# Four-layer graph network on one core: edges sorted into rows of four of one destination, counts taken inside the convolutions

## The chip, the cores and the metric

One core of a Trainium2 chip runs the whole program in a single launch. The metric is device microseconds (us) of that core. The runs of the kernel before gave a median of 10,698.41 us (3 runs, 10,681.92 to 10,779.56). TensorE is called PE here, VectorE DVE, ScalarE ACT, GpSimd POOL and SyncE SP.

## The reference

A graph of N = 3,125 nodes with 64 features and E = 100,000 edges (`src`, `dst`, 32 attributes each; sorted by `dst`, which is denser at low numbers). Four networks run one after the other, each followed by a residual sum and a layer norm:

```python
# L0: three transformer convolutions (heads 2, 2, 1) with edge attributes
kj = k[src] + e;  vj = v[src] + e            # e = eattr @ We
alpha = sum(q[dst] * kj) / sqrt(C)
a = softmax of alpha over the edges of one dst
out = segment_sum(a * vj, dst) + x @ Ws + bs
# L1: five GAT layers (four with gelu), edges plus a self loop at each node
logit = leaky_relu(al[src] + ar[dst]); out = segment_sum(softmax(logit) * h[src], dst) + b
# L2: one GAT layer without self loops, then elu
# L3: eight-head attention in which segments are the src nodes
```

## The kernel before, in words

Nodes are cut in NB = 25 blocks of 128 (NS = 3,200 with padding). Each stage is a `phase`: a block in which every engine has its own program, ended by a barrier of all engines.

1. `group_edges` sorts the edges by block of `src` and by block of `dst`: DVE counts and ranks with operations over all 782 columns of the 128 x 782 edge tile, then POOL writes each column of the `src` order into the HBM table `edges_by_src` with one indirect DMA of 128 records (L314, 782 of them). A block's edges fill groups of 512 (`GROUPS` = 220 groups in all, the last of them empty for this graph, filled with records whose row index is 0).
2. `count_edges` walks the 220 groups by `src`. ACT and DVE build one-hot rows of 3,200 columns (L941, L969, L974), PE multiplies them (L914), DVE adds them to a running total (L953), and a finished 128 x 3,200 block goes to HBM as `edge_counts`, with a bf16 mask `edges_absent` beside it. POOL meanwhile scatters the `dst` order (L830, 782 indirect DMAs of 144-byte records).
3. Three convolutions. `project` makes the q, k, v and skip rows. `attend` walks the 220 groups by `dst` in a ring of four buffers: SP loads records (L552, L554) and the block's q rows, POOL gathers 4 x 128 rows of k and v (L575), PE turns the one-hot matrix of each 128 edges, spreads q and the running maximum, and sums; DVE forms keys, logits, maxima and weights; ACT builds 8 candidate tiles (L678) and takes two exponentials (L685, L691). In ACT's program the order for one step is `neg`, `hot_t`, `attr_t`, candidates, `ex`, `att`, then the store of the history row. DVE's `wval` (L718) of one step needs the `att` that ACT made in the step before. Then 25 indirect DMAs fetch the last row of each block.
4. The dense part: six `gat_layer` calls. Each loads 25 masks and 25 count blocks, DVE does two passes of 3,200 columns for each of 25 blocks (`pair_up` L1217 and the weighting L1229) after 25 passes over the masks (L1189). For the five layers with self loops POOL adds the identity to each count block (L1102).
5. The eight-head stage: `project` and `attend` over the 220 groups by `src`, then the output layer.

The order of work is the order in which each engine's program is written; engines meet only at semaphore waits, and every engine works its own list strictly from top to bottom.

## Time and profile before

| | us |
|---|---|
| profiled execution | 10,696.86 |
| its span | 10,695.0 |
| median of the runs | 10,698.41 |
| PE busy in the span | 7,322.4 (68%) |
| DVE busy | 7,904.1 (74%) |
| ACT busy | 5,082.2 (48%) |
| POOL busy | 5,415.5 (51%) |
| mean HBM traffic | 87 GB/s |

Busy shares are averages over stages with different limits, so the stages are to be read one by one: a stage's length, what each engine was busy in it, and how long a group took. The chain that ended last covers only the last 12 us (barriers cut it), so the stage table below does that work. A duration in a timeline is that of one instruction; two instructions of one engine that do not depend on each other overlap a little.

### The profile page before, as it was taken

What the parts mean: (1) busy time and instruction counts of PE and PEld (TensorE: products, weight loads), DVE (VectorE), ACT (ScalarE), POOL (GpSimd) and SP (SyncE); (2) the same over time, 40 slices, a digit from 0 to 9 for tenths busy, and PEclk for the clock granted to TensorE, in tenths of its full rate; (3) what the DMA queues carried; (4) which work ended last, traced back from release to release, by engine and by line L of the source; (5) the groups of instructions that cost most, each with busy time, mean ns of one, the idle gap of its engine ahead of it and who ended that gap; (6) DMA issues with size and microseconds to landing.
All of it is one profiled execution on the core that took longest, in us unless ns stands there. A gap on an engine that the chain in (4) does not pass through costs nothing. (4 is left out here: it accounts for less than half of the span.)

```text
span 10695.0 us, 175247 instructions
## 1 busy us (share of the span) xinstructions
PE 7322.4 (68%) x42329; PEld 5780.1 (54%) x42329; DVE 7904.1 (74%) x15626; ACT 5082.2 (48%) x10272; POOL 5415.5 (51%) x5350
## 2 busy tenths in 40 slices
PE   0000277777769999789998799974446644699996
PEld 0000133333338888678888688862222222499996
DVE  6400388889868888678887588868889998676665
ACT  0000277777757777467776355542223322354443
POOL 1777777770007666466665577751001100276664
PEclk9999988889978988788888688877778877765565
DMA  8990122221114444544445344455445454332234
GB/s 316 47 7 2 23 54 61 63 60 36 30 38 72 72 71 70 43 75 71 70 71 59 62 78 78 78 52 205 170 180 188 178 206 176 106 64 59 58 61 39
DMA packets 1654568, 922.32 MB, mean 86 GB/s; under 512 B 1513266, under 2 KB 1540610, under 8 KB 1628866
## 3 DMA queue, kind: packets, MB, share of 16 engines
q1 hardware_dynamic: 1344738, 497.17, 23.9%
q0 software_dynamic: 168608, 270.73, 15.0%
q10 hardware_dynamic: 141120, 153.24, 4.2%
q8 instruction: 41, 0.67, 0.0%
q14 instruction: 61, 0.50, 0.0%
HBM read 720.83 MB, written 212.52 MB: 87 GB/s over the span
## 5 line engine op out<-in xcount | busy, mean ns | idle before, releaser
L575 POOL DMA_INDIRECT got<-table_conv,rec x2640 | 2582.5, 978 | 2054.3 <-DMA attr<-edges_by_dst 1044.3
L914 PE MATMUL ps_edges<-hot_src,hot_dst 128*128 128x400 f16 x7040 | 1361.6, 358 | 1450.1 <-ACT hot_src L974 1427.3
L914 PEld LDWEIGHTS ps_edges<-hot_src,hot_dst 128*128 128x128 f16 x7040 | 719.9, 104 | 2091.6 <-issue 1284.6
L678 ACT ACTIVATE cand<-neg,logit 128x128 f32<-128x128 f32 x4400 | 1354.9, 390 | 146.6 <-DVE logit L742 134.6
L575 POOL DMA_INDIRECT got<-table_heads,rec x880 | 872.5, 991 | 849.5 <-DMA rec<-edges_by_src 591.6
L644 PEld LDWEIGHTS ps_max<-group_max,hot_t 128*128 128x128 f32 x7040 | 1006.3, 217 | 454.3 <-DVE group_max L757 442.1
L644 PE MATMUL ps_max<-group_max,hot_t 128*128 128x2 f32 (+1 forms) x7040 | 1023.4, 267 | 255.2 <-DVE group_max L757 254.9
L600 PE MATMUL ps_q<-node_q,hot_t 128*128 128x64 f32 x7040 | 1166.4, 319 | 1.4 <-ACT hot_t L663 1.4
L629 PE MATMUL ps_sum<-wval,hot 128*128 128x66 f32 (+2 forms) x7040 | 1094.2, 310 | 4.2 <-DVE wval L718 4.1
L629 PEld LDWEIGHTS ps_sum<-wval,hot 128*128 128x128 f32 x7040 | 1088.7, 236 | 5.5 <-DVE wval L718 5.4
L600 PEld LDWEIGHTS ps_q<-node_q,hot_t 128*128 128x128 f32 x7040 | 1060.3, 230 | 3.3 <-ACT hot_t L663 2.2
L1138 PE MATMUL ps_dense<-pair,table_nodes 128*65 128x512 f32 (+1 forms) x2100 | 849.9, 558 | 267.3 <-DVE pair L1229 267.3
L953 DVE SCALAR_TENSOR_TENSOR total<-total,keep_src,ps_edges 128x800 f32<-128x800 f32 x880 | 880.5, 1047 | 201.4 <-PE ps_edges L914 200.9
L830 POOL DMA_INDIRECT edges_by_dst<-send,slots_dst x782 | 898.0, 1148 | 240.8 <-issue 238.0
L314 POOL DMA_INDIRECT edges_by_src<-meta,pos_i x782 | 766.7, 980 | 458.3 <-issue 238.1
L609 PE MATMUL ps_cand<-ident,cand 128*128 128x128 f32 x5280 | 961.6, 333 | 5.2 <-ACT cand L678 5.2
L1102 POOL TENSOR_TENSOR count<-count,ident 128x128 f32<-128x128 f32 x125 | 172.6, 1381 | 1478.1 <-DMA count<-edge_counts 1478.1
L658 ACT ACTIVATE neg<-hot,minus_big 128x512 f32<-128x512 f32 x880 | 636.2, 723 | 595.4 <-DVE hot L710 589.0
L663 ACT ACTIVATE hot_t<-ps_hot 128x512 f32<-128x512 f32 x880 | 525.4, 597 | 741.1 <-PE ps_hot L616 719.2
L969 ACT ACTIVATE distance<-column,ends 128x3200 f32<-128x3200 f16 x220 | 652.0, 2964 | 409.0 <-issue 374.4
L757 DVE TENSOR_REDUCE group_max<-ps_cand 128x2 f32<-128x1024 f32 (+1 forms) x880 | 834.9, 949 | 1.3 <-PE ps_cand L609 1.2
L609 PEld LDWEIGHTS ps_cand<-ident,cand 128*128 128x128 f32 x5280 | 807.2, 186 | 8.0 <-ACT cand L678 6.1
(207 smaller groups left out, 12066.4 us busy)
## 6 DMA issues: line engine op xcount, KB each, us to landing
count<-edge_counts SPq DMA_DIRECT2D x150, 1600.0 KB
pair<-edges_absent SPq DMA_DIRECT2D x150, 800.0 KB
attr<-edges_by_dst SPq DMA_DIRECT2D x660, 64.0 KB
got<-table_conv,rec POOLq DMA_INDIRECT x2640
edge_counts<-zero ACTq DMA_DIRECT2D x25, 1600.0 KB
edge_counts<-total ACTq DMA_DIRECT2D x25, 1600.0 KB
node_q<-table_q SPq DMA_DIRECT2D x880, 32.0 KB
edges_absent<-all_absent ACTq DMA_DIRECT2D x25, 800.0 KB
```

Of the source, the lines that this page charges most:

```text
L314: pool.indirect_dma_start(first.table, bass.IndirectOffsetOnAxis(ap=slots[0][0:taking_part(c), c:c + 1], axis=0), metas[0][0:taking_part(c ...
L575: pool.indirect_dma_start(got[:, slot, t, :], None, table, bass.IndirectOffsetOnAxis(ap=rec[:, slot, t, 0:1].bitcast(I32), axis=0),).then_ ...
L600: m = pe.matmul(q_both[sl % 2][:, t, :], hot_t[:, sl, t, :], node_q[:, sl, :], start=True, stop=True)
L609: m = pe.transpose(ps_cand[:, h, t, :], cand[:, h, t, :], st.ident[:, :])
L629: m = pe.matmul(ps_sum[:, sl % 2, 0:VW], hot[:, sl, t, :], wval[:, sl % 2, t, :], start=t == 0, stop=t == G - 1)
L644: m = pe.matmul(ps_max[:, t, :], hot_t[:, sl, t, :], group_max[:, :], start=True, stop=True)
L678: m = act.activation(cand[:, h, t, :], neg[:, par, t, :], ACT.Identity, bias=bias)
L757: dve.tensor_reduce(group_max[:, :], ps_cand[:, :, :, :].rearrange("p m g e -> p m (g e)"), AX.X, ALU.max).then_inc(s["group_max_ready"], 1)
L830: pool.indirect_dma_start(table, bass.IndirectOffsetOnAxis(ap=slots[0:rows, at:at + 1], axis=0), send[0:rows, n % 3, c, :], None).then_inc ...
L914: m = pe.matmul(ps[:, 2 * c + h, 0:COLS], hot_dst[:, par, t, :], hot_src[:, par, t, at:at + COLS], start=t == 0, stop=t == G - 1)
L953: dve.scalar_tensor_tensor(total[:, par, at].rearrange("p (h c) -> p h c", h=2), total[:, 1 - par, at].rearrange("p (h c) -> p h c", h=2), ...
L1138: m = pe.matmul(dn.ps[0:D + 1, c, 0:n], st.table[:, b, 0:D + 1], dn.pair[:, b % SLOTS, 512 * c:512 * c + n], start=b == 0, stop=b == NB - 1)
```

## The change

- **Rows of four.** The `dst` order is now by node: a row holds 4 edges of one destination, a group 128 rows, and `ROWGROUPS` = 240 groups take the place of 220. Empty slots carry row index 0 and a large negative third field, which becomes part of the logit.
- **`sort_edges`** takes the place of `group_edges` and `count_edges`. After a counting pass (34 batches of one-hot matmuls) it goes through the 782 columns one at a time: PE turns the column's node numbers and one-hot rows, looks up how many slots of each node are taken, and updates that tile; ACT copies two results; DVE ranks and adds. When a batch of 23 columns is done, POOL scatters it (L333). The ranking by `src` is cut into pieces between the batches, and its records and slots are held in HBM.
- **`attend_rows`** does the convolutions. It builds one-hot tiles of 128 columns instead of 512, and does the `src` x `dst` counting for a third of the source columns in each convolution (widths 1,000, 1,000 and 1,200): DVE writes 2.5 one-hot rows of that width, ACT the other 1.5 (two Square, one Relu), PE multiplies them, DVE adds the result to a running snapshot, SP stores it for every group (`edge_totals`).
- **`turn_counts`** is a new phase before the dense layers: for 25 slabs it reads a 128-column slice of all blocks, takes differences of neighbouring snapshots, transposes them on PE and writes `edge_counts` (self loops included) and `edges_absent`.
- **The `src` scatter** (POOL, 782 indirect DMAs) runs in seven shares inside `turn_counts` and the six `gat_layer` calls. POOL's addition of the identity is gone; the layer without self loops subtracts it on DVE.

```diff
+ROWGROUPS = -(-((E + (G - 1) * N) // G + NB * (P - 1)) // P // RING) * RING
+THIRDS = ((0, 1000), (1000, 1000), (2000, 1200))
+SHARES = [range(0, 6), range(6, 11), range(11, 16), range(16, 21), range(21, 26), range(26, 30), range(30, 34)]
...
+            # sort_edges, PE, for c in range(EC + 1):
+                        if c >= 2:
+                            pe.wait_ge(ranked, c - 1)
+                        pe.transpose(ps_row[:, c % 2, 0:P], node[:, c:c + 1].broadcast_to([P, P]), st.ident[:, :]).then_inc(row_turned, 1)
...
+                        pe.matmul(ps_lo[:, c % 2, 0:P], hot_lo[:, n % 2, j, :], ident16[:, :], start=True, stop=True).then_inc(lo_turned, 1)
...
+                        pe.wait_ge(lo_ready, c)
+                        pe.wait_ge(snapped, c)
...
+                        pe.matmul(ps_look[:, (c - 1) % 2, 0:NB], lo_t[:, (c - 1) % 2, :], taken[:, (c - 1) % 2, :],
+                                  start=True, stop=True).then_inc(looked, 1)
+                        pe.matmul(ps_taken[:, 0:NB], st.ident[:, :], taken[:, (c - 1) % 2, :], start=True, stop=False)
+                        pe.matmul(ps_taken[:, 0:NB], hot_lo[:, n % 2, j, :], hot_hi[:, n % 2, j, :], start=False,
+                                  stop=True).then_inc(updated, 1)
+            # sort_edges, ACT
+                    act.wait_ge(updated, c + 1)
+                    act.activation(taken[:, c % 2, :], ps_taken[:, 0:NB], ACT.Identity).then_inc(snapped, 1)
...
+            # attend_rows, ACT, one step i
+                    if on(2):
+                        act.wait_ge(s["ex_in_ready"], g + 1)
+                        act.activation(ex[:, slot % 2, :], ex_in[:, slot % 2, :], ACT.Exp).then_inc(s["ex_ready"], 1)
+                    if on(1):
...
+                        act.activation(distance[:, half:half + width], column[:, :], ACT.Square, scale=-1.0,
+                                       bias=rec[:, sl, G - 1, 3:4]).then_inc(s["distance_ready"], 1)
+                        act.activation(distance[:, 0:half], column[:, width - half:width], ACT.Square, scale=-1.0,
+                                       bias=rec[:, sl, G - 2, 3:4]).then_inc(s["distance_ready"], 1)
...
+                        act.wait_ge(s["distance_ready"], 2 * g + 2)
+                        act.activation(hot_src[:, sl % 2, G - 2:G, :].rearrange("p t s -> p (t s)")[:, width - half:2 * width],
+                                       distance[:, :], ACT.Relu, scale=-1.0, bias=st.ones[:, 0:1]).then_inc(s["last_src_ready"], 1)
+                    if on(2):
+                        act.wait_ge(s["diff_ready"], g + 1)
...
+                        act.activation(wval[:, slot % 2, :, :, C], diff[:, slot % 2, :, :], ACT.Exp).then_inc(s["att_ready"], 1)
...
+            # attend_rows, DVE, one step i
+                    if on(3):
+                        g = i - 3
+                        dve.wait_ge(s["att_ready"], g + 1)
+                        dve.tensor_tensor(wval[:, three % 2, :, :, 0:C], ...
...
+            # turn_counts, SP
+            for b in range(NB + 1):
+                if b < NB:
+                    if b >= 2:
+                        sp.wait_ge(stepped, 2 * (b - 1))
+                    sp.dma_start(slab[b % 2], by_source[:, :, b * P:(b + 1) * P]).then_inc(slab_in[b % 2], 16)
+                if b >= 1:
+                    g = b - 1
+                    sp.wait_ge(looped, g + 1)
+                    sp.dma_start(edge_counts[g], whole_count[g % 2]).then_inc(kept[g % 2], 16)
+                    sp.dma_start(absent[g], gone[g % 2]).then_inc(gone_kept[g % 2], 16)
...
             # gat_layer, POOL
-            for b in range(NB if loops else 0):
-                pool.wait_ge(count_in[b % SLOTS], 16 * (b // SLOTS + 1))
-                own = dn.count[:, b % SLOTS, b * P:(b + 1) * P]
-                pool.tensor_tensor(own, own, st.ident[:, :], ALU.add).then_inc(looped, 1)
+            held.scatter(pool, batches, held_in)
```

ACT's program in the loop of a convolution, one step, before (`neg`, `hot_t`, `attr_t` and `cand` are the tiles of the group just loaded, `ex` and `att` the two exponentials):

```order
L658 ACTIVATE neg<-hot,minus_big 128x512
L663 ACTIVATE hot_t<-ps_hot 128x512
L668 ACTIVATE attr_t<-ps_attr 128x128
L678 ACTIVATE cand<-neg,logit 128x128 x8
L682 ISA
L685 ACTIVATE ex<-ex_in 128x4
L691 ACTIVATE att<-diff 128x8
```

And now, the same place in the first convolution (`distance` and `hot_src` are the one-hot rows of the count, the activation into `wval` is the exponential that was `att`):

```order
L1160 ACTIVATE turned<-ps_turn 128x256
L1162 ACTIVATE away<-ps_turn,big 128x128
L1171 ACTIVATE old<-sums,ex 128x33 x2
L1176 ACTIVATE ex<-ex_in 128x2
L1181 ACTIVATE distance<-column,rec 128x1000
L1183 ACTIVATE distance<-column,rec 128x500
L1187 ISA
L1188 ACTIVATE hot_src<-distance,ones 128x1500
L1195 ACTIVATE wval<-diff 128x8
```

The exponential of `ex` and that of the weights stood next to each other; three activations of 1,000, 500 and 1,500 columns now stand between them.

DVE's program in the same loop now, from the product that needs ACT's second exponential to `ex_in`, which ACT's first one needs (the ISA row of `offers` subtracts and takes a maximum over 128 columns, the one behind it reads the result out; the pair stands there once for each head):

```order
L1220 TENSOR_TENSOR wval<-wval,pairs 128x8x32
L1223 ISA
L1226 TENSOR_TENSOR snap<-snap,ps_count 128x1000
L1234 ISA offers,group_max<-ps_top,away 128x128
L1234 ISA group_max 128x1
...
L1243 TENSOR_TENSOR pairs<-got,ps_q 128x512
...
L1250 SCALAR_TENSOR_TENSOR run_max<-run_max,fresh_dst,group_max 128x2
L1257 TENSOR_TENSOR prod<-pairs,ps_q 128x256
L1265 SCALAR_TENSOR_TENSOR ex_in<-run_max,fresh_dst 128x2
```

Before, `wval` was followed by `key`, `vals`, `prod`, `logit`, the maximum and `run_max`; the addition to the snapshot of 1,000 columns is new between the two.

PE's program of one column in `sort_edges` (before, the sorting had only four matmuls of its own):

```order
L361 MATMUL ps_row<-ident,node 128x128
L365 MATMUL ps_lo<-ident_262,hot_lo 128x128
L372 MATMUL ps_look<-taken,lo_t 128x25
L374 MATMUL ps_taken<-taken,ident 128x25
L375 MATMUL ps_taken<-hot_hi,hot_lo 128x25
```

These five stand there 782 times, where POOL's scatter alone stood before.

## Rows read from the trace of the kernel before

**Rows 1.** Stages: start and end, length, busy by engine, clock, DMA share, GB/s.

```profile
60.00:222.00 162.00, 1.05 (x4) 0.93 (x4) 130.12 (x156) 0.00 (x0) 0.57 (x1) 1.00 1.00 405
222.00:1238.00 1016.00, 1.05 (x4) 0.93 (x4) 153.51 (x210) 0.00 (x0) 771.49 (x785) 1.00 0.75 31
1238.00:3110.00 1872.00, 1361.62 (x7040) 719.88 (x7040) 1653.63 (x1984) 1379.07 (x466) 920.91 (x814) 0.90 0.18 49
3110.00:4513.00 1403.00, 1233.17 (x8659) 1145.51 (x8660) 1133.71 (x3343) 918.53 (x2865) 885.48 (x905) 0.85 0.44 66
4513.00:5915.00 1402.00, 1231.05 (x8653) 1144.45 (x8651) 1130.15 (x3338) 917.98 (x2865) 889.38 (x905) 0.85 0.43 66
5915.00:7222.00 1307.00, 1140.37 (x7775) 1039.40 (x7775) 975.17 (x2903) 686.90 (x1987) 878.39 (x905) 0.83 0.47 71
7222.00:9232.00 2010.00, 1042.74 (x3020) 439.00 (x3021) 1783.04 (x744) 540.53 (x316) 172.58 (x125) 0.78 0.51 184
9232.00:10695.00 1463.00, 1311.36 (x7178) 1289.98 (x7176) 939.90 (x2940) 639.22 (x1772) 896.08 (x905) 0.60 0.33 57
```

**Rows 2.** Page, part 5: POOL's indirect DMAs: busy us, mean ns, idle before.

```profile
L575 POOL DMA_INDIRECT got<-table_conv,rec x2640 | 2582.5, 978 | 2054.3 <-DMA attr<-edges_by_dst 1044.3
L314 POOL DMA_INDIRECT edges_by_src<-meta,pos_i x782 | 766.7, 980 | 458.3 <-issue 238.1
```

**Rows 3.** Page, part 5: one-hot rows of 3,200 columns in the counting stage.

```profile
L941 DVE TENSOR_SCALAR hot_src<-column,ends 128x3200 f16<-128x3200 f16 x660 | 655.4, 1053 | 0.0
L969 ACT ACTIVATE distance<-column,ends 128x3200 f32<-128x3200 f16 x220 | 652.0, 2964 | 409.0 <-issue 374.4
```

**Rows 4.** Groups by line, first convolution, 3,500 to 4,400 us: ACT's shorter operations.

```profile
L658 ACT ACTIVATE neg<-hot,minus_big 128x512 f32<-128x512 f32 x157 | 113.6, 723 | 80.2 <-DVE hot L710 78.8 <-issue 0.6
L668 ACT ACTIVATE attr_t<-ps_attr 128x128 f32<-128x128 f32 x157 | 42.8, 272 | 0.0
L685 ACT ACTIVATE ex<-ex_in 128x4 f32<-128x4 f32 x157 | 30.1, 192 | 0.0
```

**Rows 5.** Timeline, first convolution: start us, duration us, engine, what.

```profile
3599.67 0.43 DVE L718 SCALAR_TENSOR_TENSOR wval<-att,vals 128x264 f32<-128x264 f32 x1
3600.02 0.42 DVE L736 TENSOR_TENSOR key<-got,ps_q 128x256 f32<-128x256 f32 x1
3603.34 0.22 DVE L768 SCALAR_TENSOR_TENSOR ex_in<-run_max,fresh_dst 128x2 f32<-128x2 f32 x1
3603.81 0.95 PE L644 MATMUL ps_max<-group_max,hot_t 128*128 128x2 f32 x8
...
4461.48 0.21 ACT L691 ACTIVATE att<-diff 128x8 f32<-128x8 f32 x1 [0.68 <-DVE diff L796]
4461.72 0.43 DVE L718 SCALAR_TENSOR_TENSOR wval<-att,vals 128x264 f32<-128x264 f32 x1 [0.27 <-ACT att L691]
```

**Rows 6.** Timeline near 5,810 us, the last groups of a convolution: SP's record loads.

```profile
5812.21 0.37 SPq L552 DMA_DIRECT2D rec<-edges_by_dst  x1
5820.69 0.37 SPq L552 DMA_DIRECT2D rec<-edges_by_dst  x1
```

**Rows 7.** Timeline of the sorting stage: two f32 matmuls (two records each) on a quiet PE.

```profile
113.04 0.62 PE L324 MATMUL ps_counts<-counts,later 128*128 128x25 f32 x2 [113.04 <-DVE rank L353]
113.49 0.60 PE L325 MATMUL ps_counts<-counts,ones 128*128 128x25 f32 x2
```

**Rows 8.** Groups by line, whole span: DVE's work on 782 columns.

```profile
L371 DVE TENSOR_TENSOR_SCAN rank<-mask,base,zero 128x782 f32<-128x782 int32 x50 | 92.3, 1847 | 6.1
L368 DVE TENSOR_SCALAR mask<-blk,iota_f 128x782 int32<-128x782 f32 x50 | 35.9, 719 | 19.7 <-DVE pos L374 19.2 <-DVE base L365 0.5
```

**Rows 9.** As rows 1, for 11 us in which only two table stores ran.

```profile
3160.00:3171.00 11.00, 0.00 (x0) 0.00 (x0) 0.00 (x0) 0.00 (x0) 0.00 (x0) 0.50 1.19 221
```

**Rows 10.** DVE's first dense pass: layers with self loops, then the one without.

```profile
L1217 DVE SCALAR_TENSOR_TENSOR pair<-u_row,al,v_row x125: 3536/3737/3823, 7349.8 to 8850.2; 128x3200 f32<-128x3200 f32 x125
...
L1217 DVE SCALAR_TENSOR_TENSOR pair<-u_row,al,v_row x25: 3545/3553/3565, 9014.0 to 9177.1; 128x3200 f32<-128x3200 f32 x25
```

More of the change, by code:

```diff
@@ L214, in taking_part, with sort_edges @@
     return P if c < EC - 1 else REST
-class Sort:
-    def __init__(self, key, row, eattr, table, graph):
-        self.key, self.row, self.eattr, self.table, self.graph = key, row, eattr, table, graph
-        self.width = table.shape[1]
-def group_edges(nc, st, first, second, scattered, zeroed_counts, absent, slots_held, raw):
-    sorts = (first, second)
-    starts = EC // SC
-    pairs = starts // 2
-    tiles = GROUPS * G
+def sort_edges(nc, st, w, records_dst, by_dst, records_src, by_src, held_records, held_slots, scattered):
+    F16 = mybir.dt.float16
     fills = 16
-    assert EC % (2 * SC) == 0 and REST < P and tiles % fills == 0
+    batches = EC // SC
+    COUNTING = -(-NB // 4)
+    assert COUNTING + 2 <= batches - NB and EC % SC == 0 and REST < P and (ROWGROUPS * G) % fills == 0 and (GROUPS * G) % fills == 0
     with ExitStack() as ctx:
@@ new lines, in _ @@
+                for n in range(batches):
+                    hots(n, False)
+                dve.wait_ge(hist, batches)
+                chain.step(dve.tensor_scalar(small[0][:, :], ps_count[:, 0, 0:NB], float(G - 1), None, ALU.add))
+                chain.step(dve.tensor_scalar(small[1][:, :], small[0][:, :], G.bit_length() - 1, None, ALU.logical_shift_right))
+                dve.tensor_copy(nrow[:, :], small[1][:, :]).then_inc(rows_counted, 1)
+                dve.wait_ge(row_sums, 2)
+                chain.step(dve.tensor_scalar(small[0][:, :], ps_count[:, 2, 0:NB], float(P - 1), None, ALU.add))
@@ L401, in project @@
+                chain.step(dve.tensor_tensor(to_end[:, :], to_end[:, :], none[:, :], ALU.mult))
+                chain.step(dve.tensor_tensor(last[:, :], last[:, :], to_end[:, :], ALU.add))
+                group_marks(by_src, GROUPS, src_group)
 def project(nc, st, weights, k_rows, parts, table, q_table, sh, logits=None):
@@ L438, in _ @@
                 chain = Chain(dve, dve_step)
-                for h in range(sh.heads if table is not None else 0):
+                for h in range(sh.heads if table is not None and sh.kind != "conv" else 0):
                     one = h * (sh.c + 1) + sh.c
@@ new lines, in attend_rows @@
+        away = sb("away", [P, RING, P])
+        offers = sb("offers", [P, 2, H, P])
+        prod = sb("prod", [P, G, D])
+        raw = sb("raw", [P, 2, G, H])
+        logit = sb("logit", [P, 2, G, H])
+        top = sb("top", [P, 2, H])
+        group_max = sb("group_max", [P, 2, H])
+        run_max = sb("run_max", [P, 2, H])
+        ex_in = sb("ex_in", [P, 2, H])
+        ex = sb("ex", [P, 2, H])
+        diff = sb("diff", [P, 2, G, H])
+        wval = sb("wval", [P, 2, G, H, C + 1])
+        old = sb("old", [P, VW])
@@ L1001, with _ @@
+        with phase(nc, "nothing") as (block, _sems):
+            @block.gpsimd
+            def _(pool):
+                for b in range(NB):
+                    pool.indirect_dma_start(st.acc[:, b, 0:VW], None, history,
+                                            bass.IndirectOffsetOnAxis(ap=graph.last_rows[:, b:b + 1], axis=0)
+                                            ).then_inc(collected, 16)
+                pool.wait_ge(collected, 16 * NB * (calls + 1))
 class Dense:
@@ L1068, in gat_layer @@
+def gat_layer(nc, st, dn, edge_counts, absent, weights, k_rows, loops, to_columns, held, batches):
     low, out = dn.v, dn.u
@@ L1087, in _ @@
         def _(sp):
+            held.load(sp, batches, held_in)
             for b in range(NB):
```

872 lines of the change are left out of this document (598 added, 274 removed).

## The prediction

> **What bounds the kernel now.** I read the table of stages first [rows 1]. Preparation (everything up to the first convolution) takes 3,110 us: 222 of loading and ranking, 1,016 in which POOL issues 782 scatters back to back (766.7 us busy and 0.30 us of issue each, 1.28 us apart [rows 2]), and 1,872 in which PE, DVE and ACT count. The three convolutions take 1,403, 1,402 and 1,307 us, the dense part 2,010, the heads and the end 1,463. Then I read groups by line and timelines inside a stage, for what one step costs. In a convolution a group takes some 5.8 us; PE is busy 88% of the stage, DVE 81%, POOL issues four gathers of 978 ns and 0.3 us each: all are near their limit, none is far ahead. The dense part is DVE's (1,783 of 2,010 us).
>
> DVE's prices: 256 f32 columns 0.42 us [rows 5], 3,200 columns 3.55 us [rows 10], so 1.062 ns a column; 1,000 columns 1.21, 1,200 1.42, 512 0.69, 3,072 3.41 us. From `wval` to `key` it is 0.35 us though `wval` takes 0.43 [rows 5]: neighbours overlap by 0.08. ACT's: 512 columns 0.72 [rows 4], 3,200 2.96 us [rows 3], so 0.834 ns a column; 500 columns 0.71, 600 0.80, 1,000 1.13, 1,200 1.30, 1,500 1.55, 1,800 1.80 us.
>
> **Part 1, preparation.** It now goes through 782 columns, each a chain: ACT copies `taken`, PE looks up, copies and updates it, ACT copies again. PE's two f32 matmuls took from 113.04 to 113.49 + 0.60 = 114.09, 1.05 us [rows 7]; that PE was quiet, and I take the columns to run like this, because their small matmuls leave it mostly waiting. The stage with the smallest matmuls (heads) has a granted clock of 0.60, so partly the lower level of 1.2 GHz [rows 1]. The f16 update adds some 0.15, ACT's copy of 25 columns 0.19 (0.27 for 128 [rows 4], less 103 columns), the two hand-overs 0.03 each (`att` ends at 4461.69, `wval` starts at 4461.72 [rows 5]). Together 1.45 us a column, 1,134 us. PE's two other transposes lie under ACT's copy. DVE needs about 0.65 us for a column, but in each batch of 23 it also does two lumps of about 4 us: the next one-hot tiles (2,944 and 575 columns: 3.3 + 0.8) and one piece of the `src` ranking (0.72 + 1.85 [rows 8] and a predicated copy of about 1). PE can go on for two columns (2.9 us) meanwhile, so each lump costs 1.2 us or so: 34 x 2.5 = 85 us. In front stand about 77 us of loads and splits and 34 batches of one-hot tiles in the counting pass, 3.9 us each: with some 5 us of prefix sums, 215. Behind, POOL's last batch, 35 us. POOL needs 1.28 x 782 = 1,001 us and is hidden under the columns; it becomes the bound if they fall under 1.28. Sum 215 + 1,134 + 85 + 35 = 1,469, and 7 for zeroing: 1,476 in place of 3,110, **-1,634**.
>
> **Part 2, the convolutions.** DVE's list for a step adds up to 5.5 us (1.13 of it the snapshot, 1.2 the three one-hot pieces: 3,200 columns of f16 take 1.05 [rows 3], so 1,000 about 0.48 less the overlap), ACT's to 4.6, POOL's to 5.0. Against each alone a group would take about 6 us. But the order of ACT's list makes a ring. ACT's first exponential waits for DVE's `ex_in`; then ACT, strictly in order, does 1,000, 500 and 1,500 columns; only then the second exponential, for which DVE's `wval` of the next step waits; and `ex_in` of that step stands behind `wval` on DVE. Once round:
> - ACT: hand-over 0.03, `ex` 0.11 (0.19 [rows 4] less the overlap), 1.05, 0.71, a wait for its own result 0.10, 1.47, exponential 0.21, hand-over 0.03: 3.71.
> - DVE: `wval` 0.35, snapshot 1.13, two reductions of 128 columns with their read-outs 0.70 (not seen in this trace: two plain operations of 128 columns would be 0.4, so 0.4 to 0.9), `pairs` 0.61, `run_max` 0.14, `prod` 0.38, `ex_in` 0.22 [rows 5]: 3.53.
>
> So 7.25 us a group. In the third (one head, 1,200 and 1,800 columns) ACT needs 4.22 and DVE 0.35 + 1.34 + 0.35 + 0.61 + 0.14 + 0.38 + 0.22 = 3.39: 7.6. Of 240 groups about 22 at the end are empty and gather row 0 alone; such groups take 7.0 to 8.5 us before [rows 6], so 7.9 now too. A stage is 218 x 7.25 + 22 x 7.9 + 25 for filling + 112 for projection and last rows (the 1,403 less 1,291 of groups) = 1,891; the third 218 x 7.6 + 174 + 25 + 120 = 1,976. Against 1,403, 1,402 and 1,307 that is **+1,646**. SP's snapshots (512 KB a group, 70 GB/s more beside 66) lie under the ring: the DMA share is 0.44 [rows 1]. POOL's gathers slow down while DVE runs its fast forms, at most by the 1.7 us of these in a step: 6.7, still below 7.25, and each gather has two steps of slack.
>
> **Part 3, `turn_counts`.** SP loads a slab only after it has issued the stores of the slab two before, and those wait for DVE's last step on it; DVE takes the differences of the new slab before that last step. So stores, load and DVE follow each other. Stores: 2.46 MB at the 405 GB/s of the first stretch [rows 1]: 6.1 us. Load: 3,200 runs of 512 B; two table stores of 6,400 runs (520 and 256 B) took 11 us [rows 9], so 5.5. Issue and landing 2.5. DVE: differences 3.4 + 0.2, mask (3,200 columns in the double-rate form, about 1.9), own block 0.3 and a wait: 5.9. That is 20 us, 25 times, and 15 for start and end: **+515**. The Trainium skill ("DMA: Bandwidth & Descriptors", Specifications) puts the size from which transfers run at line rate at 512 B. By it the load would take 1.6 MB / 435 GB/s = 3.8 us and the phase 43 us less; the row of 221 GB/s mixes both sizes, and no row has this load alone.
>
> **Part 4, dense.** POOL's additions go; `pair_up` falls from 3.74 to 3.55 us [rows 10] in 125 of 150 blocks: -24; the subtraction on DVE in the last layer costs 25 x 0.4 = +10. POOL's share of scatters (115 x 1.28 = 150 us) lies under a layer of 335 us, its 16-byte records under a DMA share of 0.51. **-14.** The heads stay.
>
> **Sum.** 10,695 - 1,634 + 1,646 + 515 - 14 = 11,208; the span stood 3 us under the median. I predict 11,210 us, 4.8% slower.
>
> **Rivals.**
> - *No ring* (each engine alone sets the pace): ACT's one-hot work would have to be done before DVE's `ex_in` is there. For it: no engine's own list exceeds 5.6 us. Against: both waits stand in the code in that order. Then 6.0 us a group: 218 x 6.0 + 174 + 137 = 1,619 twice and about 1,660: 858 us less, 10,350. This is the side on which it is faster; it decides from 6.5 us a group down. 10%.
> - *PE becomes the bound of the convolutions*: eight f16 matmuls of 500 columns a group are 1.7 us at 2.4 GHz and 3.3 at 1.2, and with the small ones (four f32 in 0.95 us warm [rows 5], twice that at the lower level) about 7.4 in all at 1.2. Mixed into the ring: 8.0 a group, +400: 11,600. For: the heads' clock. Against: the convolutions run at 0.83 to 0.85 [rows 1] and stream more columns now. 12%.
> - *Columns at POOL's pace*: if PE keeps 2.4 GHz, a pair of f32 matmuls is 0.48 and the chain 1.05; POOL's 1.28 decides, preparation ends near 1,260: 10,990. The Trainium skill ("TensorE: Matmul & The Clock Gate", Part 1) says that sustained activity releases the clock; whether this chain counts as such no row shows. 12%.
> - *Only two of the three losses come* (the turning overlaps, or the reductions cost 0.4, with columns at POOL's pace): 10,800 to 10,900, or just no change. 6%.
>
> **Chances and range.** My own case has 60%: 11,000 to 11,450. Faster by over 1% 9%, within 1% (about what a measurement of this kernel can tell from no change) 5%, slower 86%. The range takes in PE as a bound above and the columns at POOL's pace below, and leaves out the case without a ring: 10,880 to 11,650.
>
> **What would show it.** Right: the first convolution starts near 1,480; inside it groups come every 7.2 us, DVE waits about 1.5 us before `wval` for ACT, and ACT about 2 us before `ex` for DVE, while neither exceeds 80% busy; `turn_counts` takes about 500 us with DVE under a third busy; dense layers as long as before with scatters at their start. Wrong: groups near 6 us; columns at 1.28 or over 1.8 us; scatters reaching past a dense layer's end, or DVE waiting for counts there.

## The result: 0.7% slower, where 4.8% was forecast

The changed kernel takes 10,786.22 us (median of 5 runs, 10,760.27 to 10,809.57) beside 10,703.0 us before: a ratio of 1.0071, 95% interval 1.0038 to 1.0104. The forecast was 11,210 us, range 10,880 to 11,650. So the sign was right, but the time lies below the range, and what came is a change of under 1%, which had been given 5%. The stages of the profiled execution (span 10,784.4 us), with the columns of [rows 1]; in order: the 782 columns of the sorting (216 us in front of them and 42 behind are left out), the first convolution (the second, 1,771 us, reads alike), the third, `turn_counts`, dense layers, heads and end:

```profile
216.00:1383.00 1167.00, 1075.28 (x5474) 868.77 (x5474) 662.08 (x3395) 366.41 (x1561) 807.79 (x759) 1.00 0.13 23
...
1425.00:3197.00 1772.00, 1267.54 (x6315) 782.24 (x6315) 1288.97 (x4831) 1068.63 (x2165) 958.21 (x986) 0.90 0.53 126
...
4968.00:6855.00 1887.00, 1356.39 (x7035) 916.04 (x7035) 1323.78 (x4357) 1144.26 (x1927) 964.34 (x986) 0.83 0.52 131
6855.00:7361.00 506.00, 126.66 (x628) 119.66 (x629) 144.69 (x119) 91.40 (x176) 170.12 (x138) 0.59 0.66 204
7361.00:9339.00 1978.00, 1033.03 (x3005) 429.63 (x3003) 1762.88 (x744) 539.12 (x315) 1628.65 (x644) 0.78 0.53 188
9339.00:10784.00 1445.00, 1295.21 (x7190) 1270.90 (x7190) 940.54 (x2949) 642.25 (x1773) 889.01 (x905) 0.60 0.32 57
```

| stage | before [rows 1] | forecast | after |
|---|---|---|---|
| preparation | 3,110 | 1,476 | 1,425 |
| three convolutions | 4,112 | 5,758 | 5,430 |
| `turn_counts` | - | 515 | 506 |
| dense layers | 2,010 | 1,996 | 1,978 |
| heads and end | 1,463 | 1,463 | 1,445 |

The difference of 424 us between 11,208 and the span is 328 in the convolutions, 51 in preparation, and 45 in the rest. Each stage that was forecast to change moved to the forecast side; since -1,685 and +1,824 (convolutions and turning together) nearly cancel, 6% on the one term moves the sum out of the range.

The ring of the prediction stands in the timeline of one step in the first convolution (start us, duration us, engine, what, and in brackets the wait before):

```profile
2401.22 0.20 ACT L1195 ACTIVATE wval<-diff 128x8 f32<-128x8 f32 x1
...
2401.45 0.48 DVE L1220 TENSOR_TENSOR wval<-wval,pairs 128x256 f32<-128x256 f32 x1 [1.27 <-ACT wval L1195]
...
2401.85 1.18 DVE L1226 TENSOR_TENSOR snap<-snap,ps_count 128x1000 f32<-128x1000 f32 x1
...
2402.96 0.28 DVE L1234 CUSTOM_DVE_ANT_0 offers<-ps_top,away 128x128 f32<-128x128 f32 x1
...
2403.38 0.68 DVE L1243 TENSOR_TENSOR pairs<-got,ps_q 128x512 f32<-128x512 f32 x1
...
2403.98 0.21 DVE L1250 SCALAR_TENSOR_TENSOR run_max<-run_max,fresh_dst,group_max 128x2 f32<-128x2 f32 x1
2404.11 0.41 DVE L1257 TENSOR_TENSOR prod<-pairs,ps_q 128x256 f32<-128x256 f32 x1
...
2404.44 0.21 DVE L1265 SCALAR_TENSOR_TENSOR ex_in<-run_max,fresh_dst 128x2 f32<-128x2 f32 x1
...
2404.68 0.20 ACT L1176 ACTIVATE ex<-ex_in 128x2 f32<-128x2 f32 x1 [2.32 <-DVE ex_in L1265]
2404.79 1.11 ACT L1181 ACTIVATE distance<-column,rec 128x1000 f32<-128x1000 f16 x1
...
2405.81 0.70 ACT L1183 ACTIVATE distance<-column,rec 128x500 f32<-128x500 f16 x1
...
2406.54 1.54 ACT L1188 ACTIVATE hot_src<-distance,ones 128x1500 f16<-128x1500 f32 x1
...
2407.99 0.20 ACT L1195 ACTIVATE wval<-diff 128x8 f32<-128x8 f32 x1
```

From one `wval` of ACT to the next it is 6.77 us, and every start in between follows from the one before: DVE waits 1.27 us for ACT, ACT 2.32 us for DVE. Through the whole stage the interval is that regular: the groups take 6.73 us in the first two convolutions and 7.21 in the third. (These are the 218 groups with edges; the 22 empty ones at the end of each convolution take 8.1 to 8.3 us, and 8.0 to 8.5 in the runs below.)

### The profile page after: what moved, and what is told of

It is laid out like the page before. It is cut to its first block and busy times, and to the rows that moved or that the text cites. A ratio compares the mean times of both kernels' runs of the same rounds, so it can differ in the third digit from the quotient of the medians.

```text
span 10784.4 us, 171981 instructions
## 1 busy us (share of the span) xinstructions
PE 7439.2 (69%) x36752; PEld 5186.1 (48%) x36752; DVE 7596.1 (70%) x21413; ACT 4922.1 (46%) x10085; POOL 6404.2 (59%) x5433
## 5 line engine op out<-in xcount | busy, mean ns | idle before, releaser
L1399 POOL DMA_INDIRECT edges_by_src<-held_meta,held_place x782 | 1798.8, 2300 | 654.2 <-DMA held_place<-held_slots 418.0
L1100 PE MATMUL ps_count<-hot_src,hot 128*128 128x500 f16 (+1 forms) x6720 | 1856.4, 413 | 161.6 <-DVE snap L1226 134.5
L1134 PE MATMUL ps_sum<-wval,hot 128*128 128x66 f32 (+1 forms) x5760 | 876.7, 300 | 600.9 <-DVE wval L1220 600.7
L1188 ACT ACTIVATE hot_src<-distance,ones 128x1500 f16<-128x1500 f32 (+1 forms) x720 | 1172.9, 1629 | 25.1
L333 POOL DMA_INDIRECT edges_by_dst<-send,slots x782 | 832.2, 1064 | 581.0 <-DVE send L513 353.1
L1100 PEld LDWEIGHTS ps_count<-hot_src,hot 128*128 128x128 f16 x6720 | 719.3, 121 | 722.9 <-issue 450.0
L1226 DVE TENSOR_TENSOR snap<-snap,ps_count 128x1000 f32<-128x1000 f32 (+1 forms) x720 | 904.0, 1255 | 84.7 <-DMA edge_totals<-snap 82.5
L1205 DVE TENSOR_SCALAR hot_src<-column,rec 128x1000 f16<-128x1000 f16 (+3 forms) x2160 | 952.3, 446 | 0.0
L1181 ACT ACTIVATE distance<-column,rec 128x1000 f32<-128x1000 f16 (+1 forms) x720 | 841.4, 1169 | 0.0
L1640 DVE SCALAR_TENSOR_TENSOR pair<-u_row,al,v_row 128x3200 f32<-128x3200 f32 x150 | 531.0, 3543 | 7.4 <-PE ps_dense L1561 7.2
```

The lines of the kernel that those rows point to most:

```text
L333: pool.indirect_dma_start(records_dst, bass.IndirectOffsetOnAxis(ap=slots[0][0:part, at:at + 1], axis=0), send[0:part, n % 3, c, :], None) ...
L1100: m = pe.matmul(ps_count[:, n, 0:size], hot16[:, sl, :], hot_src[:, sl % 2, t, at:at + size], start=t == 0, stop=t == G - 1)
L1134: m = pe.matmul(ps_sum[:, 0:VW], hot[:, sl, :], wval[:, sl % 2, t, :, :].rearrange("p h c -> p (h c)"), start=t == 0, stop=t == G - 1)
L1181: act.activation(distance[:, half:half + width], column[:, :], ACT.Square, scale=-1.0, bias=rec[:, sl, G - 1, 3:4]).then_inc(s["distance_r ...
L1188: act.activation(hot_src[:, sl % 2, G - 2:G, :].rearrange("p t s -> p (t s)")[:, width - half:2 * width], distance[:, :], ACT.Relu, scale= ...
L1205: return dve.tensor_scalar(hot_src[:, one % 2, t, 0:upto], column[:, 0:upto], rec[:, one, t, 3:4], None, ALU.is_equal)
```

## Experiments in the convolutions

The theory: the order of ACT's program ties ACT and DVE into one circle, whose length is the group's time. The rival: one engine's own work (PE's, at 71% busy in the stage, before all) is the limit. In each run below the time of a group is read from the rows of ACT's exponential of the weights between 1,600 and 2,600 us: last start less first start, over their number less one. A whole time without an interval is that of one run. For the changed kernel itself:

```profile
L1195 ACT ACTIVATE wval<-diff x149: 197/199/202, 1599.8 to 2596.5; 128x8 f32<-128x8 f32 x149
```

That is 996.7 / 148 = 6.73 us.

**Weights before the one-hot rows.** ACT's program, one step:

```diff
                         act.activation(ex[:, slot % 2, :], ex_in[:, slot % 2, :], ACT.Exp).then_inc(s["ex_ready"], 1)
+                    if on(2):
...
+                        act.activation(wval[:, slot % 2, :, :, C], diff[:, slot % 2, :, :], ACT.Exp).then_inc(s["att_ready"], 1)
                     if on(1):
...
-                    if on(2):
...
-                        act.activation(wval[:, slot % 2, :, :, C], diff[:, slot % 2, :, :], ACT.Exp).then_inc(s["att_ready"], 1)
```

> Edit to the changed kernel: in ACT's program of a convolution the exponential of the weights moves ahead of the three one-hot activations; every operation stays. Ring theory (the group's 6.73 us is the circle ex, 1,000, 500 and 1,500 columns, weights, wval, snapshot, pairs, ex_in): the circle is cut, DVE's own list of 5.5 us decides, a group takes 5.5 to 6.0 us in the convolutions of two heads and 5.7 to 6.3 in the third, 218 x 0.7 to 1.2 us less three times, so 10,000 to 10,330 us. Rival (PE, with a busy share of 0.7 and sequencing between, sets 6.73): groups stay within 0.1 us of 6.73, 10,786.

```profile
L1182 ACT ACTIVATE wval<-diff x186: 215/216/218, 1602.8 to 2598.4; 128x8 f32<-128x8 f32 x186
```

995.6 / 185 = 5.38 us a group. The kernel takes 9,867.81 us, a ratio to the kernel before of 0.9215 (0.9193 to 0.9237): nothing but one activation stands elsewhere, and the change turns from 0.7% slower to 7.8% faster. The gain lies beyond the expected 10,000 to 10,330: the group is 1.35 us shorter, not 0.7 to 1.2, because DVE's list is 5.3 us long and not 5.5, and DVE is now the limit; in the third convolution the group fell by 1.55, to 5.66. The stretch 1,500 to 2,600 us of this run (columns of [rows 1]):

```profile
1500.00:2600.00 1100.00, 890.88 (x5324) 578.61 (x5323) 1077.31 (x4093) 903.70 (x1841) 791.83 (x822) 0.99 0.67 169
```

DVE is busy 98%. PE, which the rival had as the limit, does its work in 4.4 us a group at a granted clock of 0.99.

**One-hot rows before both exponentials.** The block with `ex` moves behind the three one-hot activations instead.

> Edit to the changed kernel: in ACT's program the exponential ex moves behind the three one-hot activations, next to the one of the weights, so that ACT does the one-hot rows while DVE is between wval and ex_in. Ring theory: what counts is only that the three activations don't stand between ex and the weights; a group takes 5.3 to 5.6 us as in the first run, the whole some 9,870 to 10,050 us. Rival (the first run gained because the weights came earlier relative to everything else): later ex delays old, sums and the maximum, groups stay above 6.3.

```profile
L1195 ACT ACTIVATE wval<-diff x182: 197/199/217, 1603.7 to 2597.6; 128x8 f32<-128x8 f32 x182
```

5.49 us a group, 9,990.4 us in all (with heads 48 us longer than in the changed kernel). So the early weights are no necessity: it is enough that the 3.2 us don't stand between the two exponentials.

**One square twice.** ACT repeats the square of 500 (600) columns into a spare tile.

```diff
+                        act.activation(spare[:, :], column[:, width - half:width], ACT.Square, scale=-1.0,
+                                       bias=rec[:, sl, G - 2, 3:4]).then_inc(s["distance_ready"], 1)
```

> Edit to the changed kernel: ACT takes the square of 500 (600) columns a second time, into a spare tile, in every step; no other engine gets anything. Ring theory: each group grows by that operation's own 0.70 us (0.78 in the third convolution), to 7.43 and 7.99, about +500 us in all: 11,280. Rival (another engine sets the pace, ACT with 4.6 of 6.73 us has room for 0.7): groups stay at 6.73.

```profile
L1198 ACT ACTIVATE wval<-diff x137: 197/199/201, 1600.8 to 2596.5; 128x8 f32<-128x8 f32 x137
```

7.32 us a group, and 7.89 in the third convolution: +0.59 and +0.68 for an operation that takes 0.70 and about 0.78 alone (neighbours overlap by 0.1). The whole takes 11,189.47 us. The expected 11,280 had left out that overlap, and the 22 empty groups of each convolution did not grow at all. ACT had been busy 4.4 of 6.73 us, and yet all that the operation added to ACT's row of work was added to the group.

**The snapshot after `ex_in`.** DVE's addition to `snap` moves from behind `wval` to behind `ex_in`; ACT's order stays.

> Edit to the changed kernel: DVE's addition to the snapshot (1.11 us) moves from ahead of the reductions to right behind ex_in; ACT's order stays as the change has it, and so do all operations. Ring theory: the circle loses exactly that operation, 6.73 - 1.11 = 5.6 us a group (DVE's own list, 5.3 us in the first run, lies just under it), and about 7.21 - 1.3 = 5.9 in the third convolution; the whole falls to about 10,000 us. Rival (ACT's activations alone are the cause, DVE's side doesn't matter, since DVE idles 1.3 us a group anyway): groups stay at 6.73.

```profile
L1195 ACT ACTIVATE wval<-diff x148: 197/200/218, 1606.7 to 2596.4; 128x8 f32<-128x8 f32 x148
```

6.73 us on average (6.84 in the third convolution, where it had been 7.21) and 10,737.04 us in all: next to no gain, as the rival had it. But the average hides two kinds of groups. Four stretches, each from the end of one addition to `snap` to the end of the next (columns of [rows 1]; the granted clock is the third figure from the end):

```profile
2403.44:2410.71 7.27, 5.60 (x26) 3.72 (x26) 5.54 (x21) 4.58 (x10) 4.07 (x5) 0.77 0.49 140
2410.71:2417.85 7.14, 5.57 (x26) 3.56 (x26) 5.62 (x21) 4.65 (x10) 3.40 (x5) 0.76 0.45 115
2417.85:2423.62 5.77, 4.21 (x26) 2.87 (x26) 5.56 (x21) 4.54 (x10) 3.52 (x4) 1.00 0.56 147
...
2445.16:2450.78 5.62, 3.99 (x26) 2.89 (x26) 5.30 (x21) 4.54 (x10) 3.33 (x4) 1.00 0.52 147
```

Of 216 such intervals in the first convolution 63 last 5.61 to 5.77 us, about as the theory had it (6.73 less 1.11 is 5.62), and 153 last 7.04 to 7.28. TensorE's granted clock tells the two kinds apart without exception: it is 1.00 in each of the 63 and 0.76 or 0.77 in each of the 153. The second convolution reads alike (66 and 150), and in the third 101 groups of 5.9 to 6.2 us stand at 0.99 or 1.00 and 115 of 7.4 us and more at 0.79 or less. PE's row in a long group shows how the clock gets into the group's time:

```profile
2403.68 1.56 PE L1100 MATMUL ps_count<-hot_src,hot 128*128 128x500 f16 x4 [1.77 <-DVE snap L1266]
```

PE may not overwrite `ps_count` before the snapshot has read it; now it waits 1.77 us for the addition, and behind it in PE's strict list stand the maximum, four more such matmuls and all that DVE's next step needs. That is a second circle, through DVE and PE. The eight matmuls of 500 columns in it start 0.42 us apart at the lower level and 0.21 us at the full one, up to 1.7 us more in all. In the long groups shown DVE waits for PE's `ps_top`, 1.0 to 1.3 us at a time; in the short ones it waits for ACT's `wval` as in the first circle. So the second circle decides at the lower level, with some 7.1 us, and the first at the full one. In the changed kernel the clock falls as well, and the group does not follow it: in its first convolution all groups last 6.72 to 6.98 us, at a granted clock of under 0.6 in 19 of them and of 1.00 in 133. What lets the clock fall was not tested. What the run does show: moving work out of one circle can put it into another, and the expectation had looked at the snapshot's consumer on DVE only.

**No counting.** ACT's three activations, DVE's one-hot pieces and snapshot addition and PE's f16 matmuls are left out.

> Edit to the changed kernel: the counting inside the convolutions is left out (ACT's three activations, DVE's one-hot pieces and the snapshot addition, PE's eight f16 matmuls); SP still stores a snapshot of zeros for every group, so the edge counts are all zero and the dense layers compute on them. Ring theory: without ACT's 3.2 us and the snapshot's 1.1 the circle is 2.5 us and POOL decides with four gathers of 0.95 + 0.3: 5.0 to 5.2 us a group in all three convolutions, 10,786 - 480 x 1.6 - 240 x 2.1, about 9,500. So the counting would cost 0.2 us a group in the order of the first run and 1.6 to 2.1 in the order of the change. Rival (HBM traffic of the snapshots holds the groups up): they stay above 6 us.

```profile
L1173 ACT ACTIVATE wval<-diff x197: 215/216/218, 1604.1 to 2594.8; 128x8 f32<-128x8 f32 x197
```

5.05 us a group, and POOL is never idle but for its issue times:

```profile
L1076 POOL DMA_INDIRECT got<-table_conv,rec x796 | 757.9, 952 | 242.6 <-issue 236.2 <-DMA attr<-edges_by_dst 5.5 <-DVE pairs L1213 0.9
```

SP still stores a snapshot for every group, so the traffic of the snapshots was not what held the groups up. The whole takes 9,675.48 us, above the expected 9,500 or so: its heads ran 58 us longer than those of the changed kernel (see below), and the expectation had let the 22 empty groups of each convolution gain as well. So counting inside a convolution costs 5.38 - 5.05 = 0.33 us a group once the circle is cut, and 1.68 us in the order that the change has.

## Experiments in the other stages

**Update before look-up.** The timeline of one column in the sorting stage of the changed kernel:

```profile
700.80 0.59 PE L372 MATMUL ps_look<-taken,lo_t 128*128 128x25 f32 x2
...
701.21 0.60 PE L374 MATMUL ps_taken<-taken,ident 128*128 128x25 f32 x2
...
701.64 0.20 PE L375 MATMUL ps_taken<-hot_hi,hot_lo 128*128 128x25 f16 x1
...
701.88 0.19 ACT L386 ACTIVATE taken<-ps_taken 128x25 f32<-128x25 f32 x1 [0.69 <-PE ps_taken L375]
...
702.17 0.59 PE L372 MATMUL ps_look<-taken,lo_t 128*128 128x25 f32 x2
```

0.41 + 0.43 + 0.24 + 0.29 = 1.37 us. The edit lets PE do the two matmuls into `ps_taken` first and `ps_look` after them.

```diff
-                        pe.matmul(ps_look[:, (c - 1) % 2, 0:NB], lo_t[:, (c - 1) % 2, :], taken[:, (c - 1) % 2, :],
-                                  start=True, stop=True).then_inc(looked, 1)
                         pe.matmul(ps_taken[:, 0:NB], st.ident[:, :], taken[:, (c - 1) % 2, :], start=True, stop=False)
                         pe.matmul(ps_taken[:, 0:NB], hot_lo[:, n % 2, j, :], hot_hi[:, n % 2, j, :], start=False,
                                   stop=True).then_inc(updated, 1)
+                        pe.matmul(ps_look[:, (c - 1) % 2, 0:NB], lo_t[:, (c - 1) % 2, :], taken[:, (c - 1) % 2, :],
+                                  start=True, stop=True).then_inc(looked, 1)
```

> Edit to the changed kernel: in sort_edges PE updates the tile of taken slots first and does the look-up after it, so that the look-up (0.41 us) runs while ACT copies the update. Theory A (a chain through ps_taken and ACT sets the 1.37 us between columns): the chain is 0.43 + 0.24 + 0.29 = 0.96 us, PE's own sequence about 1.1, so columns come 1.1 to 1.2 us apart between lumps; POOL's 1.28 then decides and the sort ends 80 to 140 us earlier. Theory B (PE's sequence of seven passes with their weight loads sets it): 1.3 to 1.4 us as before.

The look-ups then come 1.21 us apart, so the chain had been the limit and not PE's sequence (theory A); that the new value, above the chain's 0.96, is PE's own was not tested. But all 782 columns end only 66 us earlier:

```profile
L375 PE MATMUL ps_look<-taken,lo_t x1564: 387/388/388, 216.4 to 1316.7; 128*128 128x25 f32 x196
```

That is 1,100 us or 1.41 a column: DVE's lumps now cost 0.20 a column where they cost 0.12, and POOL, which needs 1.26, is not the bound that it had been expected to be. The stage ends 61 us earlier (80 to 140 were expected); of the 82 us by which the whole fell (10,704.43 us) the other 21 are the heads' own spread.

**Slab loads ahead.** In `turn_counts`, after's timeline for SP and DVE:

```profile
7148.12 0.32 SPq L1435 DMA_DIRECT2D edge_counts<-count  x1
...
7148.96 0.92 SPq L1431 DMA_DIRECT2D pair<-edge_totals  x1
```

```profile
7162.18 0.23 DVE L1472 COPY v_row<-pair 128x128 f32<-128x128 f32 x1 [14.09 <-DMA pair<-edge_totals]
...
7165.60 1.82 DVE L1480 TENSOR_SCALAR u_row<-count 128x3200 bf16<-128x3200 f32 x1
```

Stores, then the load, 13.2 us until it has landed, then 5.6 us of DVE: 19.7 us a slab.

```diff
+            sp.dma_start(slab[0], by_source[:, :, 0:P]).then_inc(slab_in[0], 16)
             for b in range(NB + 1):
-                if b < NB:
-                    if b >= 2:
-                        sp.wait_ge(stepped, 2 * (b - 1))
-                    sp.dma_start(slab[b % 2], by_source[:, :, b * P:(b + 1) * P]).then_inc(slab_in[b % 2], 16)
+                if b < NB - 1:
+                    if b >= 1:
+                        sp.wait_ge(stepped, 2 * b)
+                    sp.dma_start(slab[(b + 1) % 2], by_source[:, :, (b + 1) * P:(b + 2) * P]).then_inc(slab_in[(b + 1) % 2], 16)
```

> Edit to the changed kernel: in turn_counts SP issues the load of slab b+1 before the stores of slab b-1, not after them; the waits of each stay right. The prediction's theory (stores, load and DVE follow each other, 19.7 us a slab): the load lies under DVE and ACT's work of the slab before, and a slab takes 10 to 13 us (4 MB moved at some 400 GB/s is 10), the phase falls from about 500 us to 270 to 340, the whole to about 10,580. Rival (the phase is bound by the bandwidth of reading 512-byte runs, so order changes nothing): 19 to 20 us a slab, 10,786.

```profile
6996.63 0.23 DVE L1473 COPY v_row<-pair 128x128 f32<-128x128 f32 x1 [6.22 <-DMA pair<-edge_totals]
...
7008.33 0.23 DVE L1473 COPY pair<-pair 128x128 f32<-128x128 f32 x1 [6.15 <-DMA pair<-edge_totals]
```

11.7 us a slab; the phase is 187 us shorter, the whole 10,585.55 us, as expected. Now it is the DMA that binds, by the stretch 6,890 to 7,120 us (DMA share 1.08, 349 GB/s):

```profile
6890.00:7120.00 230.00, 97.40 (x485) 92.09 (x486) 107.78 (x79) 69.58 (x135) 192.20 (x125) 0.65 1.08 349
```

**All three edits together.**

> Edit to the changed kernel: the three edits of the first runs together (weights before the one-hot activations; slab loads ahead of the stores; update before look-up). They sit in different stages, so if each worked where the theory puts it, their gains add: 9,868 less 201 less 82 is 9,585 us. If one of the gains only moved a wait to another stage, it stays above 9,700.

9,641.28 us, a ratio to the kernel before of 0.9014 (0.8997 to 0.9031). The three gains add: 61 us less in preparation, 190 less in `turn_counts`, and convolutions at 5.38 us a group, as in the first run. Of the 56 us above the expectation 37 are explained by it having taken over totals in which the heads had been 16 and 21 us shorter, which belonged to no edit; the heads here were 27 us longer than in the changed kernel, in the first run 16. This is the version that beats both kernels.

**Scatter in the dense layers.** In the changed kernel a scatter there took not 0.95 us:

```profile
L1399 POOL DMA_INDIRECT edges_by_src<-held_meta,held_place x782 | 1798.8, 2300 | 654.2 <-DMA held_place<-held_slots 418.0 <-issue 236.1
```

In the first four layers 115 scatters took 313 us, 2.75 each with the issue, of a layer's 328. Two runs ask whether it mattered and from where it would: other shares (161 in the first three layers), and none in the dense layers.

```diff
-SHARES = [range(0, 6), range(6, 11), range(11, 16), range(16, 21), range(21, 26), range(26, 30), range(30, 34)]
+SHARES = [range(0, 6), range(6, 13), range(13, 20), range(20, 27), range(27, 32), range(32, 33), range(33, 34)]
```

> Edit to the changed kernel: the src scatter is shared out anew, 6 batches in turn_counts, then 7, 7, 7, 5, 1 and 1 in the dense layers (161 scatters in each of the first three, in place of 115). Theory A (a scatter that runs beside DVE's 3,200-column passes takes about as long as a pass, 2.75 us on average, as the profile after shows): a layer of 328 us holds some 118, the other 43 follow at 1.26, so the first three layers take about 380 us, +150 in all: 10,935. Theory B (the prediction's 1.28 us a scatter): 206 us, hidden, 10,786.

> Edit to the changed kernel: the scatters of the six dense layers are left out, those of turn_counts stay, so the heads read empty records. If the scatter costs the dense layers nothing (prediction), each stays at 328 us and the whole within 15 us of 10,786. If its 16-byte records delay the loads of masks and counts, or DVE's passes slow down beside it, the layers get shorter by 5 us or more each, 30 us and more in all.

DVE's weighting passes, second layer, in the changed kernel and without scatters:

```profile
L1653 DVE SCALAR_TENSOR_TENSOR pair<-pair,count x25: 3476/3479/3484, 7815.2 to 7978.0; 128x3200 f32<-128x3200 f32 x25
```

```profile
L1653 DVE SCALAR_TENSOR_TENSOR pair<-pair,count x25: 3479/3481/3484, 7823.5 to 7986.6; 128x3200 f32<-128x3200 f32 x25
```

Without scatters a layer is as long as with them (328 to 330 us), and the passes last 3.48 us in both (and with 161 scatters): the scatter takes nothing from DVE. (That run took 10,864.57 us and not 10,786; its heads, which read empty records, were 69 us longer than after's.) With 161 scatters the three layers take 382 to 388 us: theory A, at +58 a layer in place of +50 (the whole, 11,007.44 us, has 39 more from the heads). In the changed kernel the first layer's last scatter ends at 7,685.7 and the layer's last work at 7,692.0: 6 us of room.

**Half passes.** Each 3,200-column pass of DVE in these layers becomes two of 1,600.

> Edit to the changed kernel: DVE's three kinds of 3,200-column passes in the dense layers are each split into two instructions of 1,600 columns; nothing else changes. Theory A (a scatter on POOL gets through once for each DVE instruction, whatever its length, so its 3.1 to 3.35 us in these layers is DVE's 3.4 to 3.5 us pass): a pass of 1,600 columns takes some 1.8 us, and a scatter with its issue comes every 1.8 to 1.9 us; 115 scatters end after some 210 us of the layer instead of 313. The layers grow by the fixed part of an instruction, 75 x 0.1 us or so. Theory B (the loads of masks and counts, at a DMA share of 0.5, hold the scatters up): pace stays at 2.75 us.

In the changed kernel, POOL and DVE in the second half of a layer:

```profile
7600.63 3.10 POOL L1399 DMA_INDIRECT edges_by_src<-held_meta,held_place  x1 [0.30 <-issue]
```

```profile
7602.82 3.54 DVE L1640 SCALAR_TENSOR_TENSOR pair<-u_row,al,v_row 128x3200 f32<-128x3200 f32 x1
```

and with half passes:

```profile
7597.52 4.96 POOL L1400 DMA_INDIRECT edges_by_src<-held_meta,held_place  x1 [0.30 <-issue]
7602.78 1.49 POOL L1400 DMA_INDIRECT edges_by_src<-held_meta,held_place  x1 [0.30 <-issue]
```

```profile
7601.56 1.88 DVE L1643 SCALAR_TENSOR_TENSOR pair<-u_row,al,v_row 128x1600 f32<-128x1600 f32 x1
7603.35 1.88 DVE L1645 SCALAR_TENSOR_TENSOR pair<-u_row,al,v_row 128x1600 f32<-128x1600 f32 x1
```

and in the changed kernel at a layer's end, where DVE's long operation reads from PSUM:

```profile
7678.29 3.35 DVE L1659 RECIPROCAL v_row<-ps_dense 64x512 f32<-64x512 f32 x1
7679.52 0.96 POOL L1399 DMA_INDIRECT edges_by_src<-held_meta,held_place  x1 [0.30 <-issue]
```

In `turn_counts`, beside DVE's differences of a slab, whose two inputs lie in SBUF:

```profile
6961.77 3.35 DVE L1473 TENSOR_TENSOR v_row<-pair 128x3072 f32<-128x3072 f32 x1
6962.50 4.47 POOL L1399 DMA_INDIRECT edges_by_src<-held_meta,held_place  x1 [0.30 <-issue]
```

and in a convolution, a gather beside the addition to `snap`, one input of which lies in PSUM:

```profile
1842.90 1.19 DVE L1226 TENSOR_TENSOR snap<-snap,ps_count 128x1000 f32<-128x1000 f32 x1
1842.93 0.95 POOL L1079 DMA_INDIRECT got<-table_conv,rec  x1 [1.94 <-issue]
```

In the changed kernel a scatter ends 0.91 us after a DVE pass starts (7603.73 after 7602.82), one for each pass. With half passes they end 0.92 us after the starts of the two `pair_up` halves (7602.48, 7604.27), but the long one stretches over both halves of the weighting (L1658, L1660). The pace is 2.3 to 2.4 us in the first four layers: neither A's 1.85 nor B's 2.75. So the scatter's length follows DVE's instructions and not the loads, which were the same; why it passes at some boundaries and not at others stays open.

The last three pairs narrow it down. Beside a reciprocal of 3.35 us whose input is in PSUM a scatter takes 0.96 us, and the 43 gathers of the changed kernel that lie wholly inside an addition to `snap` take 0.94 to 0.95 us each. Beside the differences of 3,072 columns with both inputs in SBUF 11 scatters took 3.3 to 4.9 us. So two inputs from SBUF hold a scatter up, and one from PSUM with at most one from SBUF did not. It is not the only thing that does: the scatter that starts with DVE's one pass per layer over a bf16 mask (L1609, one tensor input from SBUF, 3,200 columns in 1.9 us and so at about twice the rate) took 2.0 to 2.5 us. The whole takes 10,868.85 us, since a layer grew by 8 us and the heads ran longer.

## Why the prediction missed

- **Preparation.** Right in its parts: the columns begin at 215.8 us (215 forecast), stand behind a chain through PE and ACT, and DVE's lumps cost 0.12 a column, 94 us (85 forecast). The chain is 1.37 instead of 1.45: the two f32 matmuls move on after 0.41 + 0.43 us, while I had taken 1.05 from [rows 7], which counts the end of the last. The reason given for it was wrong: I took that price to be partly the lower clock level, although [rows 1] has a granted clock of 1.00 from 60 to 222 us, where the two matmuls of [rows 7] stand; they take 0.62 and 0.60 us there and 0.59 and 0.60 us in the changed kernel. The rival of columns at POOL's pace had 12% on the condition that PE keeps 2.4 GHz. PE had a granted clock of 1.00 in the whole stage, the condition was met, and the columns still came 1.37 us apart: a pass of 25 columns took 0.38 us at the full clock, and the two f32 matmuls 0.84 from start to start where the rival had 0.48 (with which its chain would add up to 0.88, not to the 1.05 that it gives).
- **Convolutions: the term that put the time out of the range.** The ring was there, link by link, with its two waits (1.27 and 2.32 us, where about 1.5 and 2 were forecast), and two ways of taking ACT's three activations out of it brought the groups down to 5.38 and 5.49 us. Its length was not 7.25 but 6.73. By starts, forecast against the step shown: the two reductions 0.70 against 0.42, the 500 columns with the wait for the own result 0.81 against 0.73, `prod` 0.38 against 0.33, the 1,000 columns 1.05 against 1.02; `wval` alone was longer, 0.40 against 0.35 (0.36 in the middle of all steps). The reductions were an operation that no row had; I had bounded a pair by 0.4 and 0.9 and taken a value in the middle, though their rows then show 0.28 us each at 0.21 from start to start, the plain price of 128 columns. The third convolution missed likewise, 7.6 against 7.21, with its one reduction 0.21 against 0.35 and the wait for ACT's own result again nearly nothing. 218 groups x 0.52 x 2 and 218 x 0.39 are 312 of the 328 us.
- **The range.** 11,000 as the lower end of my own case would have needed the groups at about 6.95. The bound of 0.4 for the reductions alone takes 0.3 x 480 + 0.15 x 240 = 180 us off (the third convolution has one head) and gives about 11,030; nearly all of the smaller terms fell the same way. Errors of one sign in a term that is repeated 720 times do not average out.
- **`turn_counts`.** Right: 506 against 515, one slab 19.7 us with DVE under a third busy (145 of 506), and the order of SP's program as its cause (11.7 us with the load ahead). The Trainium skill ("DMA: Bandwidth & Descriptors", Specifications) puts the size from which transfers run at line rate at 512 B; by that the load had been estimated at 3.8 us. No run has that load alone; with the load ahead stores and load took 11.7 us a slab, and less 6.1 for the stores 5.6 us are left for it, close to the 5.5 taken from [rows 9]. Both are estimates: the 6.1 is itself the prediction's.
- **Dense layers.** The result was right (1,978 against 1,996, scatters hidden), a step was not: a scatter was priced at 1.28 us and took 2.75 to 3.1 in a layer. It was hidden by 6 us, not by 180; that it stayed hidden was luck.
- **Rivals.** PE as the bound did not come (clock 0.83 to 0.90, busy 71%). "No ring" did not come either, but the run without one has its groups at 5.38, so that case would have been about 9,900 and not 10,350. The 10,800 to 10,900 of the last rival lies near the measured time by luck: the turning did not overlap and the columns did not come at POOL's pace; only its shorter reductions came.

## What to carry to other kernels

- Look for circles that run through two in-order engines: add up the starts around each circle and compare it with the longest list of one engine. Here no engine was over 75% busy in the stage, and moving one 0.2 us activation was worth 8.5% of the whole.
- When a large gain and a large loss nearly cancel, the error of the sum is that of its most repeated term. Price that term by starts, from operation to operation, and let the range move all its unseen terms to one side together.
- Before an operation is moved out of a circle, list everyone who waits for it: the snapshot freed PSUM for PE, and moving it put PE into a circle that lasts 7.1 us whenever the granted clock is 0.76.

## What was not expected of the hardware

- POOL's indirect DMA took 0.95 us alone, beside the addition to `snap` with one input from PSUM and beside a 3.35 us reciprocal from PSUM, and mostly 3.1 to 3.4 us beside DVE's passes of 3,200 columns with two SBUF inputs, with its end 0.7 to 0.9 us after the start of a pass. DVE's passes kept their 3.48 us. The Trainium skill ("GPSIMD Engine Reference", Specifications) says that GpSimd shares its SBUF interfaces with VectorE, with contention beside DVE instructions in a 2-port performance mode or with two SBUF inputs. The traces agree: 3.1 us and more beside two SBUF inputs, 0.94 to 0.96 us beside an input from PSUM; and only POOL paid.
- The heads, whose instructions are the same in every kernel here, took 1,248 to 1,327 us from first to last weights exponential, with a mean granted clock from 0.64 down to 0.59 (1,253 us at 0.64, 1,269 at 0.62, 1,308 and 1,327 at 0.59). In the run whose heads read empty records they took 1,338 us at 0.58. PE was busy 97 to 98% of it. This spread, 0.7% of the whole, sits on top of every single run above and is why stages, not totals, were compared.
- The sorting stage, in which PE does only passes of 25 and 128 columns and is busy 92%, had the full clock throughout; the heads, with PE busy 97 to 98%, had about 0.6; and the first convolution without counting, with PE busy 82%, had 0.57, where with counting it had 0.92 in the changed kernel (PE busy 75%) and 0.99 with the weights first (81%). What sets the level was not tested.
